# Putting one pair's first norm, ternary values and feed-forward into the next pair's turn, and building the decay inputs by pairs

## What was changed

Attention sum and first norm of pair k - 1 now come at the start of turn k, ahead of the merged inverse; its ternary values come behind the merged inverse; its transposes stand between the solving products, its feed-forward products between state steps 2 and 3, in the banks of the projections. Its second norm's factors are taken with the head norm's, and its output is written late in turn k. The substitution of the next pair is in one piece. The projections of pair k + 2 and the gates are reordered around it, tile 5 goes behind merge_second. The decay inputs come as a transposed table (heads on partitions, from 128 columns of weights, mostly zeros, laid out in the inputs), turned by VectorE, pair 0 early in the opening and pairs 1 to 3 later; the sigmoid is built from Exp, not Tanh. The parts of the feed-forward weight are split partly on ScalarE, over the opening and turn 0. The values stay in the convolution's tile rather than in a buffer of their own. The diff, cut:

```diff
@@ -361,6 +355,7 @@
                 after(pe, tile_out, CONV_TILES, k, CONV_TILES)
                 if not first(k):
                     after(pe, gate_done, 0, k, GATE_TILES)
+                    after(pe, ffn_in, 0, k - 1, 2)
...
             def merge_second(k):
                 after(pe, x16_done, 2, k, 2)
                 after(pe, p_done, 1, k, 1)
-                if not first(k):
-                    after(pe, xqt_done, 0, k, 1)
...
                         after(pe, y_in, 0, k, 2)
-                if b == 2 and not first(k):
-                    after(pe, ffn_in, 0, k, 2)
                 for n in range(b * WB, min(U, (b + 1) * WB)):
                     c, g, i = n // G3, n % G3, n - b * WB
...
@@ -488,27 +479,34 @@
                     if n % 2:
                         mm.then_inc(y_mm, 1)
-            def feed_forward(k):
+            def ternary_turned(k):
                 after(pe, xq_done, 1, k, 1)
+                if last(k + 1):
+                    after(pe, gate_done, GATE_TILES, k + 1, GATE_TILES)
+                else:
+                    after(pe, tile_out, 5, k + 2, CONV_TILES)
                 for n in range(TT):
                     for t in range(KT):
-                        mm = pe.transpose(pg[:, :].bitcast(BF16)[:, (n * KT + t) * P:(n * KT + t + 1) * P],
+                        mm = pe.transpose(pj[:, 0, :].bitcast(BF16)[:, (n * KT + t) * P:(n * KT + t + 1) * P],
                                           xq[:, n, t * P:(t + 1) * P], identb[:, :])
                 mm.then_inc(xqt_mm, 1)
-            def feed_forward_products(k, part):
+            def feed_forward(k, part):
                 if part == 0:
                     after(pe, xqt_done, 1, k, 1)
-                    if not last(k):
-                        after(pe, at_done, 1, k + 1, 1)
+                    if first(k):
+                        pe.wait_ge(w_split, 3)
+                    if not last(k + 1):
+                        after(pe, tile_out, CONV_TILES, k + 2, CONV_TILES)
                 for n in range(2 * part, 2 * part + 2):
                     for t in range(KT):
                         for w in range(3):
-                            mm = pe.matmul(fr[:, n // 2, (n % 2) * HID:(n % 2 + 1) * HID], xq_t[:, n, t, :],
+                            mm = pe.matmul(f_bank[part][:, (n % 2) * HID:(n % 2 + 1) * HID], xq_t[:, n, t, :],
                                            wsplit[:, w, t, :], start=(t == 0 and w == 0),
                                            stop=(t == KT - 1 and w == 2))
-                    if n % 2:
-                        mm.then_inc(ffn_mm, 1)
+                mm.then_inc(ffn_mm, 1)
...
@@ -541,7 +539,13 @@
             def turn(k, front):
                 merge_second(k)
-                for b in range(5):
+                if front:
+                    project(k + 1, 5)
+                solved(k, 0)
+                solved(k, 1)
+                if not first(k):
+                    ternary_turned(k - 1)
+                for b in range(2, 5):
                     solved(k, b)
                 new_state(k, 0)
                 heads_out(k, 0)
@@ -553,69 +557,67 @@
                     if c < NC - 2:
                         new_state(k, c + 1)
                     heads_out(k, c)
+                    if not first(k) and c in (2, 3):
+                        feed_forward(k - 1, c - 2)
                 if front:
                     exponents(k + 1)
                     for g in range(G3):
                         chunk_products(k + 1, g)
                     if not last(k + 1):
-                        project(k + 2, 0)
-                        project(k + 2, 1)
-                        project(k + 2, 2)
+                        for j in range(4):
+                            project(k + 2, j)
+                    gates(k + 1, 0)
+                    gates(k + 1, 1)
                     project_out(k, 0)
                     project_out(k, 1)
-                    if not last(k + 1):
-                        project(k + 2, 3)
-                    for j in range(GATE_TILES):
-                        gates(k + 1, j)
-                    feed_forward(k)
-                    feed_forward_products(k, 0)
-                    feed_forward_products(k, 1)
+                    gates(k + 1, 2)
+                    merge(k + 1)
                     if not last(k + 1):
                         project(k + 2, 4)
-                    merge(k + 1)
-                    if not last(k + 1):
-                        project(k + 2, 5)
+            def decay_gate(i):
+                lo, hi = AB_GROUPS[i]
+                for k in range(lo, hi):
+                    at = AB_AT - 4 * (k - lo)
+                    for t in range(KT):
+                        mm = pe.matmul((pg, po)[i][:, :], wab[:, t, at:at + P],
+                                       xt[:, t, k * TOK:(k + 1) * TOK], start=(k == lo and t == 0),
+                                       stop=(k == hi - 1 and t == KT - 1))
+                mm.then_inc(ab_done, 1)
...
             pe.wait_ge(ld_wproj, 16)
             pe.wait_ge(ld_x0, 16)
             project(0, 0)
             pe.wait_ge(ld_wrest, 16)
-            for j in range(1, CONV_TILES):
+            project(0, 1)
+            pe.wait_ge(ld_ab, 16)
+            decay_gate(0)
+            for j in range(2, CONV_TILES):
                 project(0, j)
+            decay_sums(0)
             pe.wait_ge(ld_x, 16)
-            pe.wait_ge(ld_small, 16 * N_SMALL)
-            for n in range(B * T // P):
-                for t in range(KT):
-                    mm = pe.matmul(fr[:, 0, n * 2 * H:(n + 1) * 2 * H], xt[:, t, n * P:(n + 1) * P],
-                                   wab[:, t, :], start=(t == 0), stop=(t == KT - 1))
-            mm.then_inc(ab_done, 1)
-            pe.wait_ge(ld_const, 16)
-            pe.wait_ge(rep_in, 4)
-            half = B * T // P // 2
-            for n in range(2):
-                mm = pe.matmul(fr[:, 1 + n, 0:half * 8 * H], cst[:, C_REP:C_REP + P],
-                               rep_rhs[:, n * half:(n + 1) * half, :, :].rearrange("p n h c -> p (n h c)"),
-                               start=True, stop=True)
...
+            for g in range(G3):
+                chunk_products(0, g)
             for j in range(4):
                 project(1, j)
             for j in range(GATE_TILES):
                 gates(0, j)
-            for j in range(4, CONV_TILES):
-                project(1, j)
+            decay_sums(1)
             merge(0)
+            project(1, 4)
...
             def turn(k, front):
                 merge_out(k)
+                if first(k):
+                    weight_part(1)
+                if front:
+                    tile_out_of_psum(k + 1, 4)
+                if not first(k):
+                    normalize(k - 1, 0)
                 if front:
                     tile_out_of_psum(k + 1, 5)
-                if front:
-                    silu(k + 1, 0)
-                    silu(k + 1, 1)
-                for b in range(5):
+                solved_out(k, 0)
+                solved_out(k, 1)
+                if not first(k):
+                    ternary_out(k - 1)
+                for b in range(2, 5):
                     solved_out(k, b)
-                    if front and b == 1:
-                        silu(k + 1, 2)
+                if first(k):
+                    weight_part(2)
                 state_out(k, 0)
                 if front:
-                    silu(k + 1, 3)
-                    square(k + 1)
+                    for j in range(3):
+                        silu(k + 1, j)
                 for c in range(1, NC):
                     if c < NC - 1:
                         state_out(k, c)
                     if c % 2:
                         heads_out(k, c // 2)
-                    if c >= 4:
-                        heads_square(k, c - 4)
-                    if front and c == 1:
-                        silu(k + 1, 4)
-                    if front and c == 2:
-                        silu(k + 1, 5)
-                    if not front and c == 5:
-                        normalize(k - 1, 1)
+                    if not front:
+                        if c % 2:
+                            heads_square(k, c // 2)
+                        continue
+                    if c == 1:
+                        square(k + 1)
+                    if 3 <= c < 6:
+                        silu(k + 1, c)
+                    if c >= 5:
+                        heads_square(k, c - 5)
+                    if c == NC - 1:
+                        heads_square(k, 3)
                 if front:
                     exp_d(k + 1)
-                    if not first(k):
-                        normalize(k - 1, 1)
                     if not last(k + 1):
-                        tile_out_of_psum(k + 2, 0)
-                        tile_out_of_psum(k + 2, 1)
-                        tile_out_of_psum(k + 2, 2)
+                        for j in range(4):
```

(245 more changed lines are left out.)

141 lines of the change are left out of this document (69 added, 72 removed).

## The program it belongs to

```python
q = causal_dwconv_silu(x @ Wq.T, conv_wq); k = ...; v = ...      # 4 taps, by channel
beta = sigmoid(x @ Wb.T); g = -exp(A_log) * softplus(x @ Wa.T + dt_bias)
q = l2norm(q) * DK ** -0.5; k = l2norm(k)
def step(S, (qt, kt, vt, gt, bt)):
    S = S * exp(gt)
    v_new = vt - einsum('bhk,bhkv->bhv', kt, S)
    S = S + bt * (kt[..., :, None] * v_new[..., None, :])
    return S, einsum('bhk,bhkv->bhv', qt, S)
o = o * rsqrt(mean(o ** 2) + eps) * norm_w * silu(x @ Wg.T)
x = layernorm(x + o @ Wo.T)                                     # the first norm
x_q = where(x > 0.33, 0.5, where(x < -0.33, -0.5, 0)); w = ternary(weight) + rram_variation
x = layernorm(x + x_q @ w.T)                                    # the second norm
```

## The kernel as it stood

| what | value |
|---|---|
| time, median of three (lowest to highest) | 385.25 us (385.13 to 390.33) |
| the profiled execution: its time, its span | 389.6 us, 387.8 us |
| mean granted TensorE clock | 0.841 |
| VectorE busy | 282.4 us (73%) |
| TensorE matmul busy | 254.6 us (66%) |
| ScalarE busy | 139.6 us (36%) |
| chain that ended last, by engine | PE 40%, DVE 34%, issue 16%, ACT 7% |
| VectorE waits for the second merge products (L1021) | 18.7 us in 4 waits |
| VectorE waits for the transition products (L1031) | 21.3 us in 11 waits |

### Its profile

The page is one execution under the profiler, slowest core; times in us unless marked ns, Lnnn a source line. Parts: engine busy times, 40 slices in busy tenths (PEclk is TensorE's granted clock), DMA queues, the critical chain, the costliest instruction groups (busy, mean ns, idle before and its releaser), DMA issues.

```text
span 387.8 us, 15259 instructions
## 1 busy us (share of the span) xinstructions
PE 254.6 (66%) x6994; PEld 185.0 (48%) x6994; DVE 282.4 (73%) x718; ACT 139.6 (36%) x280; POOL 9.4 (2%) x14
## 2 busy tenths in 40 slices
PE   2992649876567948676698576955756647554650
PEld 1491424466544616475566254854543447553430
DVE  0574898865979987578989874979798742219996
ACT  0694515425444242273362613643513103141010
POOL 2000100001000000010000000100000000000000
PEclk9985797959999986889989969799869668995775
DMA  8700000000000010000010100000100001001001
GB/s 240 289 0 0 3 2 0 3 3 5 4 5 2 2 54 0 5 6 4 5 57 0 54 3 3 5 5 3 59 0 1 0 5 57 6 3 56 3 0 54
DMA packets 8016, 9.78 MB, mean 25 GB/s; under 512 B 1808, under 2 KB 7056, under 8 KB 7952
## 3 DMA queue, kind: packets, MB, share of 16 engines
q1 hardware_dynamic: 7024, 8.41, 6.4%
q10 hardware_dynamic: 928, 0.39, 0.4%
HBM read 6.70 MB, written 2.10 MB: 23 GB/s over the span
## 4 chain that ended last, share of the span: by engine, by line
PE 40%; DVE 34%; issue 16%; ACT 7%; DMA 2%; DVEq 0%; SPq 0%; ACTq 0%
PE fr L325 10%; PE pj L338 7%; PE pg L325 5%; PE pc L325 4%; PE fr L507 4%; PE po L325 4%; PE fr L590 2%; DVE t_all L879 2%; DVE t_all L878 2%; DVE r_all L880 2%; ACT x_buf L739 2%; DMA xt<-x_t 2%; DVE o_all L1047 1%; DVE m_o L1041 1%; PE pj L353 1%
## 5 line engine op out<-in xcount | busy, mean ns | idle before, releaser
L900 DVE SCALAR_TENSOR_TENSOR conv_buf<-raw,wconv,conv_buf 128x512 f32<-128x512 f32 x72 | 52.8, 750 | 15.3 <-ACT conv_buf L642 13.6
L338 PE MATMUL pj<-xt,wproj 128*128 128x512 f32 x96 | 49.6, 663 | 13.1 <-DMA xt<-x_t 7.2
L338 PEld LDWEIGHTS pj<-xt,wproj 128*128 128x128 f32 x96 | 19.5, 214 | 36.2 <-issue 26.4
L641 ACT ACTIVATE raw<-pj 128x512 f32<-128x512 f32 x24 | 14.3, 597 | 43.2 <-PE pj L338 43.2
L1031 DVE TENSOR_TENSOR mq<-fr,ad 128x512 f32<-128x512 f32 x12 | 8.3, 691 | 21.3 <-PE fr L325 21.3
L325 PE MATMUL fr<-kga,wu 32*32 32x64 f32 x768 | 14.7, 230 | 10.0 <-issue 9.9
L353 PE MATMUL pj<-xt,wproj 128*128 128x512 f32 x48 | 21.3, 593 | 0.0
L668 ACT ACTIVATE kq<-conv_buf 64x256 f32<-64x256 f32 (+1 forms) x24 | 11.5, 486 | 20.9 <-DVE conv_buf L900 20.8
L325 PEld LDWEIGHTS fr<-kga,wu 32*32 32x32 f32 x768 | 13.2, 116 | 11.1 <-issue 11.1
L325 PE MATMUL pg<-x,p_sb 32*32 32x16 f32 x768 | 10.0, 192 | 11.8 <-issue 11.1
L507 PE MATMUL fr<-wsplit,tok_buf 128*128 128x256 bf16 x72 | 15.1, 404 | 3.3 <-ACT tok_buf L753 3.3
(11 more groups left out here) (171 smaller groups left out, 602.5 us busy)
## 6 DMA issues: line engine op xcount, KB each, us to landing
xt<-x_t SPq DMA_DIRECT2D x1, 1536.0 KB, 9.2
res<-x SPq DMA_DIRECT2D x3, 512.0 KB, 4.1
out<-hid_buf SPq DMA_DIRECT2D x6, 256.0 KB, 2.6
wproj<-w_proj SPq DMA_DIRECT2D x1, 1024.0 KB, 7.9
xt<-x_t SPq DMA_DIRECT2D x1, 512.0 KB, 5.8
kq<-x SPq DMA_DIRECT2D x1, 512.0 KB, 3.9
out<-wu SPq DMA_DIRECT2D x2, 256.0 KB, 2.1
wout<-w_out SPq DMA_DIRECT2D x1, 384.0 KB, 9.7
```

The source lines that it names most:

```text
L338: mm = pe.matmul(pj[:, j % 2, :], wproj[:, t, j * P:(j + 1) * P], xt[:, t, k * TOK:(k + 1) * TOK], start=(t == 0), stop=(t == KT - 1))
L641: act.activation(raw[:, j, :, TAPS - 1:], bank, ACT.Copy)
L900: e = dve.scalar_tensor_tensor(out=conv[:, d, :, :], in0=raw[:, d, :, m:m + T], scalar=wconv[:, j, m:m + 1], in1=conv[:, d, :, :], op0=ALU ...
```

## Forecast, written ahead of the run

Between pairs, VectorE and the merge of the inverse were taken to set the pace. Boundaries minus 45 and turns plus 21 net minus 24, opening minus 7: 385.25 - 24 - 7 = 354, plus 3 for waits, 357 us, range 345 to 371.

## On the chip

The edit saved 6.6% of the run time.

The changed kernel took 362.47 us (median of four, 359.54 to 364.42) against 387.79 us of the kernel before beside it: a ratio of 0.934, 95% interval 0.923 to 0.945. Its profiled execution has a span of 361.0 us against 387.8, at a granted TensorE clock of 0.848 against 0.841. The engines do about the same work: VectorE is busy 278.7 us (before 282.4), TensorE's matmuls 250.0 (254.6), ScalarE 143.7 (139.6). So the time came out of waiting.

What follows compares the result with a forecast made beforehand.

Steps and rivals of the forecast that it cites:

- norm and ternary values take some 8 us between chunk matrices and rows: Between two pairs: with norm (5.6 us) and ternary values (about 2) put off, the inverse is in rows some 8 us earlier.
- the merge need not wait some 4 us for TensorE: At each boundary: with the feed-forward products put off, the merge is spared some 4 us of waiting for TensorE.
- the projection between its two halves, about 2 us, moves behind them: At each boundary: a projection of about 2 us leaves the gap between the merge's two halves.
- 15 us at each boundary: Merged inverse about 15 us earlier at each of three boundaries between pairs, minus 45 us before work comes back.
- the postponed work costs 7 us each in turns 1 and 2: Turns 1 and 2: VectorE gets back ternary values, sums and moments after the merged inverse, about plus 7 us each.
- the last turn pays 7 us: Last turn: transposes and 5.0 us of products stand in TensorE's recurrence, plus 7 us.
- the opening gives 7 us: Opening: loses 8.7 us of small decay products and spreading; ScalarE's function tables give part back; minus 7 us.
- The strongest way to the other side: Products and normalisations delay the serial state recurrence, 12 us more in each of three turns, ending at 393 us; slower: 0.04.
- 3 us held in reserve: Whole kernel: 3 us added to 354 us for waits that the new order makes, giving 357 us.

## Afterwards

### Why the prediction was right in its sum, and which step failed

The forecast was 357 us, range 345 to 371, faster with a chance of 0.9; the kernel took 362.5 against 387.8 us.

The main cause: two pieces of work left the path that sets the time, the first norm between pairs and most of the decay inputs in the opening. With the attention sum and first norm put back between the substitution steps, and nothing else, the changed kernel took 376.8 instead of 359.5 us: 17.3 us, or 5.6 at each of three boundaries between pairs, because there VectorE alone holds up the inverse, while behind the row turn, where the inverse is turned to rows for TensorE, it waits for TensorE's merge. With the new opening alone the kernel before took 378.8 instead of 387.9 us, 9.0 us. The two make 26.3 us; the whole change gave 25.3 us, and 27.9 in a second measurement.

Point by point:

- That norm and ternary values take some 8 us between chunk matrices and rows, and that this leaves the path: right. The stretch fell from 20.3 to 12.3 us at each boundary. But only the norm's part is a net gain; the ternary values and the feed-forward, whose removal shortens the boundaries too, come back in the turns (below).
- That the merge need not wait some 4 us for TensorE: right. It began 6.8, 6.3 and 4.4 us after the row turn had begun, and 1.2, 1.2 and 1.2 us after the change, 4.7 less on average.
- That "the projection between its two halves, about 2 us, moves behind them", for 15 us at each boundary: this step failed. The projection of tile 5 moved behind, but the diff puts that of tile 4 into its place at two of the three boundaries (at the third neither kernel has one), and at a granted clock of 0.50 it took 3.8 us instead of 2.0. From the start of the merge to the reading of the merged inverse it took 8.0, 9.3 and 9.1 us before and 11.0, 8.9 and 8.5 after: 0.6 longer on average, not 2 shorter. 8 and 4 and 2 had also been rounded up to 15. The boundaries gave 35.9 us, not 45.
- Nor was the projection's place worth its 2 us. With the projection of tile 4 ahead of the merge the kernel took 363.0 instead of 359.5 us, and the third boundary, which has no projection between the halves, took 9.1 us before and 8.5 after from merge to reading, like the others. Nor did products without use in TensorE's idle time, meant to keep the clock up, help: 362.2 us, no less than the changed kernel. The stretch keeps its length for another reason. At a clock of 1.00 TensorE stops by itself in the second run of small products, behind a projection too, as here at the second boundary before: merge 1.8 us, projection 2.0, second merge 2.3 and stops of 3.2 us in it. After the change, there at 0.50 through merge and projection, it does not stop, but they take 2.8, 3.8 and 2.3 us.

```profile
232.73 1.79 PE L325 MATMUL fr<-x_t,x 32*32 32x16 f32 x192
234.45 1.98 PE L338 MATMUL pj<-xt,wproj 128*128 128x512 f32 x4
236.37 0.63 PE L325 MATMUL pg<-x,p_sb 32*32 32x16 f32 x52
237.49 1.26 PE L325 MATMUL pg<-x,p_sb 32*32 32x16 f32 x128 [0.49 <-issue]
241.49 0.40 PE L325 MATMUL pg<-x,p_sb 32*32 32x16 f32 x12 [2.74 <-issue]
```

- That the postponed work costs 7 us each in turns 1 and 2: right, 5.7 and 8.1 (and 1.2 in turn 0). VectorE is busy 45.1 us in turn 1's stretch, 7.2 more.
- That the last turn pays 7 us, with 5.0 for the products: too much, it paid 3.5. The 24 products ran in 2 times 1.4 us inside the recurrence, where the clock was 1.00; ahead of the merge they had taken 4.8 to 5.0 us at 0.50 to 0.57, and their transposes had waited 5.3 us for the ternary values.
- That the opening gives 7 us: right, the first matrices came 8.1 us earlier, and 9.0 us were measured with it alone. ScalarE does load its function tables nine times in the first 62 us instead of five, at 1.3 us each, but the lead stayed.
- The strongest way to the other side, 12 us more in each of three turns from work in the state recurrence, did not occur: the stretches behind the three boundaries grew by 5.7, 8.1 and 3.5 us. The chain of waits after, in the last turn, shows how the products stand in it:

```profile
305.31 1.89 issue
307.20 0.69 PE pg L319 x34
...
309.19 1.74 issue
310.92 0.30 PE fr L319 x5
311.23 1.42 PE pj L506 x12
...
314.12 1.43 PE pj L506 x12
315.55 0.02 issue
315.57 0.70 DVE hid_buf L1146
```

TensorE stands in the recurrence at intervals for 1.7 to 1.9 us that no other engine causes; the kernel before has such stops there too, of 1.3 to 2.0 us.

The forecast gain was 28 us from 385.25; the spans fell by 26.8, the times by 25.3 from 387.8. That it came so near was luck in part, since errors offset one another: 9 us too much at the boundaries, against 3.5 too much charged to the last turn, 3 us held in reserve, and 2.4 more from the opening with the first inverse, less 1.0 us more in the turns.

### What to carry to other kernels

Work that has to be done somewhere should lie behind the hand-over that another engine waits for, not ahead of it: the same 5.6 us of norm cost 5.6 us per pair on one side of one instruction and nothing on the other. Before counting a removed item, read in the new order what takes its place in the queue, and in the trace whether the stretch had a stop that will fill the room. And when an engine's clock falls in a gap, test whether that costs anything before building on it; here neither filling the gap nor moving a projection into it made the kernel faster.

### What the runs showed of the hardware

Long runs of small products stop, at full clock often after exactly 128 of them. In the run with 12 and 8 products without use ahead of the merges, the second merge goes 61, 128 and 3 products, with stops of 0.4 and 2.2 us at full clock, and no other engine releases it; with 6 and 4 such products it goes 47, 128 and 17 at the third boundary. At half clock, behind four long products that take 3.8 us, the same 192 run in 2.8 us without a stop. 128 products carry 128 weight loads, 256 instructions. The Trainium skill, page "Advanced Engine Details and Errata", section "ISA Cache", gives a cache line of 16 KB, 256 instructions; by that the stops would be TensorE's fetch of the next line, and the trace agrees in the count. The queue that the profile calls instruction agrees in size, 0.88 MB in 54 packets, some 16 KB each:

```profile
q8 instruction: 54, 0.88, 1.0%
```

The traces agree in time as well. In the run with 12 and 8 products without use, these are the windows of the 128 products, of their end and of the stop of 2.2 us:

```profile
141.40:142.20 0.80, 0.80 (x106) 0.80 (x109) 0.00 (x0) 0.80 (x3) 0.00 (x0) 1.00 0.00 0
142.20:142.40 0.20, 0.20 (x43) 0.20 (x31) 0.00 (x0) 0.20 (x2) 0.00 (x0) 1.00 0.32 82
142.40:144.70 2.30, 0.16 (x19) 0.06 (x7) 0.00 (x0) 1.03 (x3) 0.00 (x0) 1.00 0.00 0
```

The only transfer in them is 82 GB/s for 0.20 us, 16.4 KB, and the products go on 2.4 us after it, at 144.77. So it is elsewhere. In the run with 6 and 4 such products 16.4 KB move from 283.4 to 283.6, and the products go on at 285.93; in the last turn of the changed kernel, the same from 304.75 to 305.0 and at 307.20; before the change, from 239.0 to 239.2 and at 241.49. In the run with 12 products, at the second boundary, a load of 0.5 MB (res from x) takes the queues up to 215; the 16.4 KB move at 215.6, and the stop is 3.2 us long, to 218.08. From 297 us to 322 us in the last turn of the changed kernel such transfers come one by one, 3.3 to 3.9 us apart, while 128 products run in 1.26 us. That the stops are a wait for this fetch is read from counts, sizes and times; no run changed the fetch alone. Stops of 142 and 180 products into the first merge occur too, so a count would begin with whatever went before.

The clock fell from 1.00 to 0.50 in each of the three idle stretches of 3.8 to 6.2 us ahead of the merge, and stayed at 0.50 through the merge. These are its levels of 2.4 and 1.2 GHz. Filling the idle time with 6 and 4 products kept it up for the first merge only, and the kernel did not become faster (0.934 of the time before, where the changed kernel had 0.934 and 0.929). The Trainium skill, page "TensorE: Matmul & The Clock Gate", section "What's actually happening", puts the penalty of the ramp from 1.2 to 2.4 GHz, for modelling, at under 1% of a typical kernel's span. No run here isolates that cost, as none held the clock up through all three boundaries.
